# Another order of loads, lead-in projections and short steps in a hand-ordered attention kernel

## The chip, the cores and the metric

The kernel runs on the eight cores of one Trainium2 chip. The rows of the input are split over the cores, and no core waits for another. The metric is the device time of the slowest core, in microseconds, as the median of repeated executions.

## The reference

The input x has 2 x 16384 rows of 1024 values. It is normalised row by row, and two things that start from the normalised rows are added to x: a banded attention, in which each row looks at the seven rows around it, with 16 heads of 64, and a product with a ternary weight.

```python
xn = layernorm(x)
q, k, v = xn @ w_q + b_q, xn @ w_k + b_k, xn @ w_v + b_v
scores = einsum(q, k[i-3 .. i+3]) / sqrt(64)         # outside the sequence: -inf
att = softmax(scores) @ v[i-3 .. i+3]
scale = max(mean(abs(weight)), 1e-5)
ternary = clip(round(weight / scale), -1, 1)
out = x + (att @ w_o + b_o) + xn @ (ternary * scale).T
```

## The kernel before

Each core owns 4096 rows of the output and reads a few more on either side. It works on 33 **tiles** of 128 input rows (r), 34 **windows** of 122 queries with 128 keys (i), and nine **blocks** of four windows (b), for which the Q and K projections are made. An output tile t has 128 rows again.

The order on every engine is written by hand. `q.do` appends an instruction to the list of one engine, `q.dma` to that of a DMA queue (SP's or POOL's), and `q.need` puts a wait for a named earlier event ahead of what comes next on that engine. The lists run in order: whatever stands behind a wait waits too. So the order of the Python calls is the order on each engine, and moving a call moves all its instructions past their neighbours on all engines and queues that it uses.

**Lead-in.** SP loads x tiles 0 to 3 (L197); tiles 3 and 4 go into the buffers of the softmax, `sm`. VectorE takes the statistics (L204, L209), ScalarE the reciprocal root in two steps (L214, L217), VectorE normalises into `xn`, of which there are two buffers (L225). TensorE transposes a normalised tile with eight matmuls against the identity into the PSUM tile `p_a` (L255), and ScalarE copies it into the transposed store `xnt` of its block (L261). Weights are loaded and cast to bf16 by DMAs that POOL issues (L165), half a matrix (512 columns) at a time, in two parts of 512 rows. SP's load of x4 waits until the first half of w_q is there. A Q job (L283) is eight matmuls of 128x488 for 128 columns of Q of a block; column groups 0 to 3 need the first half of w_q, 4 to 7 the second. ScalarE evicts it (L291). K jobs (L301) are the same for K; ScalarE evicts them in the lead-in (L315), VectorE later (L312). In the lead-in come, in order: the eight Q jobs of block 0, with the transposes of tiles 4 to 7 between and behind them, eight Q jobs of block 1, eight K jobs of block 0, eight of block 1.

**The ternary weight** is loaded in eight pieces (L486), of which some sit in buffers that later hold `xr`, `et` and `att`. `wf_scale` sums the absolute values over the partitions with one small matmul into `p_f` (L504) and works out the thresholds on VectorE (L507 to L514); `wf_tern` makes one piece ternary with two VectorE instructions (L522, L525). Its scratch is `brow`, into which the load of b_o goes later.

**Steps.** Step s is the loop's turn for window s. In it run the front part of window n = s + 1 (scores L354 on TensorE in two halves of eight heads, mask and maximum on VectorE L369 and L376, exponentials on ScalarE L384, the weights on VectorE L391 and L397, a transposing DMA L403) and the back part of window s (attention times V, L414, evicted by ScalarE L431), the V projection of window n (L326, evicted L339), and one output tile: `f_proj` (L444), `o_proj` (L457), x plus biases on POOL (`xr_bias`, L469), the sum on VectorE (`out_add`, L474) and the store. Output tile t is computed in one step and added in the next. Steps 4 to 31 also hold two Q and two K jobs of the next block; steps 0 to 3, 32 and 33 do not. The statistics of a coming tile are taken in a step (`stats(after)`, `rstd(after)`), and normalised and transposed by DMA in the next.

## Time and profile before

| | us |
|---|---|
| runs shown: median (lowest, highest) | 704.99 (704.03, 753.69) |
| the profiled execution's own time | 706.46 |
| its span, slowest core (3) | 704.9 |
| span of the shortest core (4) | 695.1 |
| TensorE busy in that span | 646.4 (92%) |

The span is the time from the first to the last instruction of a core. The profiled execution took 1.56 us more than its span, and 1.47 us more than the median of the runs. All times below are those of core 3 unless another is named. PEclk is the TensorE clock that was granted, as a share of full speed. A row of the timeline gives the start, the duration, the engine, the program line, and in brackets how long the engine had been idle and what ended that idle time.

### The profile page before, as it was taken

How to read it: one execution, taken by the hardware profiler on the slowest of the kernel's cores; microseconds unless marked ns; L12 is line 12 of the kernel's file. 1: busy time of each engine (PE TensorE's matmuls, PEld its weight loads, DVE VectorE, ACT ScalarE, POOL GpSimd, SP SyncE). 2: the span in 40 equal slices, each digit the busy share in tenths (PEclk: the TensorE clock that was granted, in tenths of full speed). 3: DMA queues.
4: the chain of work that ended last, by engine and by line, in shares of the span. 5: the costliest groups of instructions: out<-in, count | busy, mean ns of one | idle time of the engine just before them, and what ended most of it. 6: DMA issues, size and time to landing. Idle time of an engine off the chain costs nothing.

```text
span 704.9 us, 11682 instructions; the slowest of 8 cores (695.1 to 704.9 us)
## 1 busy us (share of the span) xinstructions
PE 646.4 (92%) x3890; PEld 300.0 (43%) x3890; DVE 435.1 (62%) x533; ACT 374.7 (53%) x1418; POOL 89.0 (13%) x52
## 2 busy tenths in 40 slices
PE   1669894989999999999999999999899999999996
PEld 1234341334444444444444444444344444555542
DVE  6135579476666666666665666666666655566662
ACT  3343366355555555555555555555555555556671
POOL 1013000231111111111111111001011111111200
PEclk9989997899999999999999999999899999999998
DMA  6989975657544454566553555554453432243322
GB/s 155 214 127 326 156 123 144 128 166 180 137 126 119 127 121 128 127 127 149 129 136 90 150 135 135 135 138 117 104 95 92 110 85 80 70 135 117 91 70 81
DMA packets 129803, 91.19 MB, mean 129 GB/s; under 512 B 107856, under 2 KB 116176, under 8 KB 129744
## 3 DMA queue, kind: packets, MB, share of 16 engines
q1 hardware_dynamic: 121296, 82.05, 44.9%
q0 software_dynamic: 8448, 8.39, 8.7%
q8 instruction: 32, 0.52, 0.3%
q14 instruction: 27, 0.22, 0.1%
HBM read 55.82 MB, written 16.78 MB: 103 GB/s over the span
## 4 chain that ended last, share of the span: by engine, by line
PE 81%; DVE 6%; DMA 4%; ACT 4%; issue 3%; POOL 1%; SPq 0%; DVEq 0%; ACTq 0%; POOLq 0%
PE p_p L301 16%; PE p_f L457 15%; PE p_p L283 15%; PE p_f L444 15%; PE p_p L326 14%; PE p_a L414 3%; DMA wq_b<-wq 3%; PE p_s L354 3%; ACT sm L384 3%; DVE sm L369 1%; DMA x<-x 1%; DVE nmx L376 1%; DVE xr L474 1%; DVE bst L204 1%; DVE xn L225 1%
## 5 line engine op out<-in xcount | busy, mean ns | idle before, releaser
L384 ACT ACTIVATE sm<-sm,nmx 122x128 f32<-122x128 f32 x544 | 210.7, 392 | 30.1 <-DVE nmx L376 30.1
L469 POOL TENSOR_TENSOR xr<-xr,brow 128x1024 f32<-128x1024 f32 x32 | 76.7, 2399 | 522.9 <-DMA xr<-x 456.1
L283 PE MATMUL p_p<-xnt,wq_b 128*128 128x488 bf16 (+1 forms) x576 | 128.1, 370 | 7.0 <-DMA wq_b<-wq 5.8
L301 PE MATMUL p_p<-xnt,wk_b 128*128 128x494 bf16 (+1 forms) x576 | 126.0, 366 | 0.0
L326 PE MATMUL p_p<-wv_b,xnt 128*128 128x512 bf16 x544 | 124.8, 383 | 0.0
L291 ACT ACTIVATE qt<-p_p,bq 128x488 bf16<-128x488 f32 (+1 forms) x72 | 46.4, 645 | 141.9 <-PE p_p L283 141.8
L444 PE MATMUL p_f<-wft_b,xnt 128*128 128x512 bf16 x512 | 119.5, 388 | 2.2 <-DVE xr L474 2.2
L457 PE MATMUL p_f<-wo_b,att 128*128 128x512 bf16 x512 | 116.5, 379 | 0.0
L384 ACT ACTIVATION_READ_ACCUMULATOR sm<-sm,nmx 122x1 f32 x544 | 104.6, 192 | 0.0
L369 DVE TENSOR_TENSOR sm<-p_s,mk_sb 122x1024 f32<-122x1024 f32 x68 | 82.9, 1219 | 30.0 <-PE p_s L354 30.0
L339 ACT CAST v<-p_p 128x512 bf16<-128x512 f32 x68 | 39.0, 574 | 98.8 <-PE p_p L326 98.8
L397 DVE TENSOR_TENSOR en<-sm,rec 122x1024 bf16<-122x1024 f32 x68 | 83.3, 1226 | 12.7 <-DVE rec L391 12.5
L312 DVE TENSOR_SCALAR kt<-p_p,bias_sb 128x494 bf16<-128x494 f32 (+1 forms) x56 | 38.9, 695 | 78.6 <-PE p_p L301 78.6
L376 DVE TENSOR_REDUCE nmx<-sm 122x8 f32<-122x1024 f32 x68 | 82.9, 1220 | 7.0
L283 PEld LDWEIGHTS p_p<-xnt,wq_b 128*128 128x128 bf16 x576 | 57.3, 100 | 68.3 <-issue 14.8
L301 PEld LDWEIGHTS p_p<-xnt,wk_b 128*128 128x128 bf16 x576 | 57.0, 99 | 58.8 <-issue 3.9
L326 PEld LDWEIGHTS p_p<-wv_b,xnt 128*128 128x128 bf16 x544 | 50.9, 98 | 61.1 <-issue 2.1
L444 PEld LDWEIGHTS p_f<-wft_b,xnt 128*128 128x128 bf16 x512 | 48.4, 100 | 60.5 <-issue 7.0
L457 PEld LDWEIGHTS p_f<-wo_b,att 128*128 128x128 bf16 x512 | 46.5, 97 | 57.4 <-issue 5.1
L391 DVE RECIPROCAL rec<-den 122x8 f32<-122x8 f32 x68 | 13.1, 192 | 75.3 <-ACT sm L384 73.0
L431 ACT ACTIVATE att<-p_a,wab 128x488 bf16<-128x488 f32 (+16 forms) x98 | 48.9, 531 | 12.6 <-PE p_a L414 12.6
L474 DVE SCALAR_TENSOR_TENSOR xr<-p_f,wab,xr 128x1024 f32<-128x1024 f32 x32 | 40.9, 1278 | 12.1 <-PE p_f L457 9.5
(54 smaller groups left out, 267.2 us busy)
## 6 DMA issues: line engine op xcount, KB each, us to landing
xr<-x SPq DMA_DIRECT2D x32, 512.0 KB, 4.6
out<-xr SPq DMA_DIRECT2D x32, 512.0 KB, 3.3
x<-x SPq DMA_DIRECT2D x31, 512.0 KB, 4.3
wq_b<-wq POOLq DMA_DIRECT2D x4, 512.0 KB, 11.8
wk_b<-wk POOLq DMA_DIRECT2D x4, 512.0 KB, 11.9
xr<-wft SPq DMA_DIRECT2D x4, 512.0 KB, 10.5
wv_b<-wv POOLq DMA_DIRECT2D x4, 512.0 KB, 14.8
wo_b<-wo POOLq DMA_DIRECT2D x4, 512.0 KB, 24.9
```

The lines of the kernel that those rows point to most:

```text
L283: q.do("tensor", lambda e, k=k: e.matmul(bank[:, 0:m], w_b["wq"][:, k * H + 128 * c:k * H + 128 * c + 128], rows_of(b, k, BQ * b + 3, m), ...
L301: q.do("tensor", lambda e, k=k: e.matmul(bank[:, 0:m], w_b["wk"][:, k * H + 128 * c:k * H + 128 * c + 128], rows_of(b, k, BQ * b, m), star ...
L326: q.do("tensor", lambda e, k=k: e.matmul(bank, rows_of(b, k, TQ * i, KW), w_b["wv"][:, k * H + 512 * jh:k * H + 512 * jh + 512], start=(k ...
L369: q.do("vector", lambda e: e.tensor_tensor(heads(sm[hf]), heads(p_s), mk[0:TQ, KW * mt:KW * mt + KW][:, None, :].broadcast_to([TQ, 8, KW]) ...
L376: q.do("vector", lambda e: e.tensor_reduce(nmx[hf][0:TQ, :], heads(sm[hf]), AX.X, ALU.max, negate=True), ("nmx", i, hf))
L384: q.do("scalar", lambda e, h=h: e.activation(sm[hf][0:TQ, KW * h:KW * h + KW], sm[hf][0:TQ, KW * h:KW * h + KW], AF.Exp, bias=nmx[hf][0:TQ ...
L397: q.do("vector", lambda e: e.tensor_tensor(heads(en[hf]), heads(sm[hf]), rec[hf][0:TQ, :][:, :, None].broadcast_to([TQ, 8, KW]), ALU.mult) ...
L431: q.do("scalar", lambda e, done=done, at=at, m=m: e.activation(att[:, :].rearrange("p (c n) -> p c n", c=8, n=AR)[:, 4 * hf:4 * hf + 4, at ...
L444: q.do("tensor", lambda e, k=k, jh=jh: e.matmul(p_f[:, 512 * jh:512 * jh + 512], rows_of(b, k, KW * t + 3, KW), w_b["wft"][:, k * H + 512 ...
L457: q.do("tensor", lambda e, k=k, jh=jh, lo=lo: e.matmul(p_f[:, 512 * jh:512 * jh + 512], att[:, lo:lo + KW], w_b["wo"][:, k * H + 512 * jh: ...
L469: q.do("gpsimd", lambda e: e.tensor_tensor(xr[t % NR][:, :], xr[t % NR][:, :], brow[:, :], ALU.add), ("xrb", t))
L474: q.do("vector", lambda e: e.scalar_tensor_tensor(xr[t % NR][:, :], p_f[:, :], wab[:, 12:13], xr[t % NR][:, :], ALU.mult, ALU.add), ("out" ...
```

## The change

Five things change in the lists.

1. The load of w_q's first half is split: POOL issues its first part when x1 has landed and its second when x2 has. The second half moves behind the landing of x6, ahead of w_k.
2. The transposes of the lead-in alternate between two PSUM tiles, `p_a` and the first bank of `p_f`; each waits for the copy of the tile two before. The small matmul of `wf_scale`, which also writes `p_f`, waits for the copy of tile 7.
3. Four Q jobs of block 0 come first, with the statistics of tiles 4 to 7 from the second on; then four of block 1, the other four of block 0, the other four of block 1.
4. `wf_scale` and the first two `wf_tern` move from between the last two K jobs of block 0 to behind the first two of block 1. The exponentials of window 0 go in groups of two, three and three over the remaining K jobs.
5. In steps without Q and K jobs (0 to 3 and 32) both V evictions stand ahead of the exponentials, the eviction of the first half of attention ahead of the exponentials of the next window's first half, `out_add` between the two masks, and normalising behind both. At the end of step 0 come, behind both transposes of window 1, the load of b_o and three loads of `xr`.

The lists of steps 4 to 31 are the same on every engine and queue, and so is step 33.

```diff
@@ -143,7 +143,8 @@
         wab = sb("wab", 16, F32)
         p_p, p_s, p_f = ps("p_p", 512 * NP), ps("p_s"), ps("p_f")
         p_a = ps("p_a", 512)
-        p_t = p_a[:, :].bitcast(BF16)
+
+        p_t = [p_a[:, :].bitcast(BF16), p_f[:, 0:512].bitcast(BF16)]
 
         wf32 = ([xr[k][:, :] for k in range(NR)]
                 + [xnt[2][:, 2 * H * k:2 * H * k + 2 * H].bitcast(F32) for k in range(2)]
@@ -159,9 +160,9 @@
             return xnt[b % 3][:, lo:lo + n]
 
 
-        def weight_load(n, half):
+        def weight_load(n, half, parts=(0, 1)):
             cols = slice(512 * half, 512 * half + 512)
-            for k in range(2):
+            for k in parts:
                 q.dma("gpsimd", f"{n}{half}", lambda e, k=k: e.dma_start(
                     w_b[n][:, 4 * k * H:(4 * k + 4) * H].rearrange("p (c n) -> p c n", c=4, n=H)[:, :, cols],
                     w_h[n][512 * k:512 * k + 512, cols].rearrange("(c p) n -> p c n", c=4, p=128)),
@@ -245,22 +246,22 @@
                   ("xnt", b, r))
             xn_read[r].append(("xnt", b, r))
 
-        t_last = []
+        t_last = {}
 
         def xn_by_pe(r, *blocks):
             q.need("tensor", ("xn", r), "idm")
-            if t_last:
-                q.need("tensor", t_last[-1])
+            if r >= 2:
+                q.need("tensor", t_last[r - 2])
             for c in range(8):
                 q.do("tensor", lambda e, c=c: e.transpose(
-                    p_t[:, KW * c:KW * c + KW], xn[r % 2][:, 128 * c:128 * c + 128], idm[:, :]),
+                    p_t[r % 2][:, KW * c:KW * c + KW], xn[r % 2][:, 128 * c:128 * c + 128], idm[:, :]),
                     ("txn", r) if c == 7 else None)
             xn_read[r].append(("txn", r))
             for b in blocks:
                 q.need("scalar", ("txn", r))
                 q.do("scalar", lambda e, b=b: e.copy(
-                    region_at(b, r), p_t.rearrange("p (c n) -> p c n", c=8, n=KW)), ("xnt", b, r))
-                t_last.append(("xnt", b, r))
+                    region_at(b, r), p_t[r % 2].rearrange("p (c n) -> p c n", c=8, n=KW)), ("xnt", b, r))
+                t_last[r] = ("xnt", b, r)
 
 
         jobs = [0]
@@ -500,7 +501,7 @@
             q.need("vector", *[("wabs", k) for k in range(8)])
             q.do("vector", lambda e: e.tensor_reduce(
                 wab[:, 8:9], wab[:, 0:8], AX.X, ALU.add), "wsum")
-            q.need("tensor", "wsum")
+            q.need("tensor", "wsum", t_last[7])
             q.do("tensor", lambda e: e.matmul(
                 p_f[:, 0:1], ones[:, :], wab[:, 8:9], start=True, stop=True), "wtot")
             q.need("vector", "wtot")
@@ -550,9 +551,10 @@
         for r in (1, 2, 3):
             x_load(r)
         constant_load()
+        q.need("gpsimd", ("x", 1))
+        weight_load("wq", 0, (0,))
         q.need("gpsimd", ("x", 2))
-        weight_load("wq", 0)
-        weight_load("wq", 1)
+        weight_load("wq", 0, (1,))
         q.need("sync", ("w", "wq", 0))
         x_load(4)
         consts()
@@ -568,18 +570,22 @@
         for r in (5, 6, 7):
             x_load(r)
         q.need("gpsimd", ("x", 6))
+        weight_load("wq", 1)
         weight_load("wk", 0)
         weight_load("wk", 1)
         xn_by_pe(3, 0, 1)
-        for c in range(8):
+        for c in range(4):
             q_job(0, c)
-            if c in (3, 5, 6, 7):
-                r = {3: 4, 5: 5, 6: 6, 7: 7}[c]
-                stats(r)
-                rstd(r)
-                normalise(r)
-                if r >= 5:
-                    xn_by_pe(r - 1, 1)
+            if c >= 1:
+                stats(3 + c)
+                rstd(3 + c)
+                normalise(3 + c)
+            if c >= 2:
+                xn_by_pe(2 + c, 1)
+        stats(7)
+        rstd(7)
+        normalise(7)
+        xn_by_pe(6, 1)
         xn_by_pe(7, 1)
         q.need("sync", ("w", "wk", 0))
         for k in range(8):
@@ -599,31 +605,31 @@
             for j, k in terns[lo:hi]:
                 wf_tern(j, k)
 
-        for c in range(8):
-            q_job(1, c)
+        for b, c in ([(1, c) for c in range(4)] + [(0, c) for c in range(4, 8)]
+                     + [(1, c) for c in range(4, 8)]):
+            q_job(b, c)
         for c in range(8):
             k_job(0, c, "scalar")
-            if c == 6:
-                wf_scale()
-                some_terns(0, 2)
         scores(0, 0)
         mask_max(0, 0)
         k_job(1, 0, "scalar")
+        k_job(1, 1, "scalar")
+        wf_scale()
+        some_terns(0, 2)
         scores(0, 1)
         mask_max(0, 1)
         some_terns(2, 4)
-        for c in range(1, 8):
+        for c in range(2, 8):
             k_job(1, c, "scalar")
-            exps(0, (c - 1) // 4, range(2 * ((c - 1) % 4), 2 * ((c - 1) % 4) + 2))
-            if c == 4:
+            exps(0, (c - 2) // 3, ((0, 1), (2, 3, 4), (5, 6, 7))[(c - 2) % 3])
+            if c == 5:
                 weights(0, 0)
                 some_terns(4, 6)
-        exps(0, 1, range(6, 8))
-        weights(0, 1)
         v_job(0, 0)
         v_evict(0, 0)
         v_job(0, 1)
         v_evict(0, 1)
+        weights(0, 1)
         e_transpose(0, 0)
         e_transpose(0, 1)
 
@@ -634,36 +640,34 @@
             r = first_tile(b) + 1 + s % BW if b < NB else NL
             return r if b < NB and r <= last_tile(b) else None
 
-        def late_terns():
-            some_terns(6, 8)
-            q.need("sync", "wft")
-            q.dma("sync", "bo", lambda e: e.dma_start(brow[:, :], bo_h[:, :]), "bo")
-            xr_load(0)
-            xr_load(1)
+        def layer_norm_step(s):
+            b, r = 2 + s // BW, stats_of_step(s)
+            if r is not None:
+                if s == 0:
+                    stats(r)
+                    rstd(r)
+                normalise(r)
+                if s % BW == 0:
+                    xn_by_dma(b, r - 1)
+                xn_by_dma(b, r)
+                if r + NX < NL:
+                    x_load(r + NX)
+
+        def output_step(s):
+            before = tile_of.get(s - 1)
+            if before is not None:
+                out_add(before)
+                store(before)
 
         for s in range(NW):
             b, w = divmod(s, BW)
             n = s + 1
-            t, before = tile_of.get(s), tile_of.get(s - 1)
-            r, after = stats_of_step(s), stats_of_step(s + 1)
+            t = tile_of.get(s)
+            after = stats_of_step(s + 1)
             qk = b >= 1 and b + 1 < NB
-            if before is not None:
-                out_add(before)
-                store(before)
-            if s == 0:
-                stats(r)
-                rstd(r)
-            if r is not None:
-                normalise(r)
-                if w == 0:
-                    xn_by_dma(b + 2, r - 1)
-                xn_by_dma(b + 2, r)
-                if r + NX < NL:
-                    x_load(r + NX)
-            if t is not None and t + 2 < NO:
-                xr_load(t + 2)
-            if t is not None and t >= 1:
-                xr_bias(t)
+            if qk or n == NW:
+                output_step(s)
+                layer_norm_step(s)
             if qk:
                 for c in (2 * w, 2 * w + 1):
                     q_job(b + 1, c)
@@ -673,23 +677,35 @@
                 mask_max(n, 0)
                 v_job(n, 0)
                 v_evict(n, 0)
-                exps(n, 0)
+                if qk:
+                    exps(n, 0)
                 v_job(n, 1)
                 v_evict(n, 1)
+                if not qk:
+                    output_step(s)
                 scores(n, 1)
                 mask_max(n, 1)
+                if not qk:
+                    layer_norm_step(s)
+            if t is not None and t + 2 < NO and t >= 1:
+                xr_load(t + 2)
+            if t is not None and t >= 1:
+                xr_bias(t)
             if after is not None:
                 stats(after)
-            if n < NW:
+            if qk and n < NW:
                 weights(n, 0)
-            if s == 0:
-                late_terns()
             att_v(s, 0)
             att_evict(s, 0)
+            if not qk and n < NW:
+                exps(n, 0)
+                weights(n, 0)
             if n < NW:
                 e_transpose(n, 0)
             if t is not None:
                 f_proj(t)
+            if s == 0:
+                some_terns(6, 8)
             if n < NW:
                 exps(n, 1, range(4))
             att_v(s, 1)
@@ -701,6 +717,11 @@
             if n < NW:
                 weights(n, 1)
                 e_transpose(n, 1)
+            if s == 0:
+                q.need("sync", "wft")
+                q.dma("sync", "bo", lambda e: e.dma_start(brow[:, :], bo_h[:, :]), "bo")
+                for k in range(3):
+                    xr_load(k)
             if t == 0:
                 bias_row()
                 xr_bias(0)
```

TensorE, the start of the program, before (x tiles 0 to 7 are transposed by L255; `xnt0` and `xnt1` are the transposed stores of blocks 0 and 1; L283 is Q, eight matmuls to a job).

```order
L255 MATMUL p_a<-idm_sb,xn0 128x128 x8
L255 MATMUL p_a<-idm_sb,xn1 128x128 x8
L283 MATMUL p_p<-xnt0,wq_b 128x488 x48
L255 MATMUL p_a<-idm_sb,xn0 128x128 x8
L283 MATMUL p_p<-xnt0,wq_b 128x488 x8
L255 MATMUL p_a<-idm_sb,xn1 128x128 x8
L283 MATMUL p_p<-xnt0,wq_b 128x488 x8
L255 MATMUL p_a<-idm_sb,xn0 128x128 x8
L255 MATMUL p_a<-idm_sb,xn1 128x128 x8
L283 MATMUL p_p<-xnt1,wq_b 128x488 x64
```

The same stretch after.

```order
L256 MATMUL p_a<-idm_sb,xn0 128x128 x8
L256 MATMUL p_f<-idm_sb,xn1 128x128 x8
L284 MATMUL p_p<-xnt0,wq_b 128x488 x24
L256 MATMUL p_a<-idm_sb,xn0 128x128 x8
L284 MATMUL p_p<-xnt0,wq_b 128x488 x8
L256 MATMUL p_f<-idm_sb,xn1 128x128 x8
L256 MATMUL p_a<-idm_sb,xn0 128x128 x8
L256 MATMUL p_f<-idm_sb,xn1 128x128 x8
L284 MATMUL p_p<-xnt1,wq_b 128x488 x32
L284 MATMUL p_p<-xnt0,wq_b 128x488 x32
L284 MATMUL p_p<-xnt1,wq_b 128x488 x32
```

Before, eight Q jobs (64 matmuls) stood behind the last transpose, now twelve (96).

ScalarE, steps 0 and 1, before (L339 evicts V, L384 are exponentials, L431 evicts attention, L214 and L217 are the two steps of the reciprocal root).

```order
L339 CAST v0<-p_p 128x512 x2
L214 ACTIVATE mv0<-mv0,cst 128x1
L217 ACTIVATE mv0<-mv0,cst 128x1
L339 CAST v1<-p_p 128x512
L384 ACTIVATE sm0,den0<-sm0,nmx0 122x128 x8
L339 CAST v1<-p_p 128x512
L431 ACTIVATE att<-p_a,wab 128x4x122
L384 ACTIVATE sm1,den1<-sm1,nmx1 122x128 x4
L431 ACTIVATE att<-p_a,wab 128x4x122
```

And after, each line number one higher.

```order
L340 CAST v0<-p_p 128x512 x2
L340 CAST v1<-p_p 128x512 x2
L215 ACTIVATE mv0<-mv0,cst 128x1
L218 ACTIVATE mv0<-mv0,cst 128x1
L432 ACTIVATE att<-p_a,wab 128x4x122
L385 ACTIVATE sm0,den0<-sm0,nmx0 122x128 x8
L385 ACTIVATE sm1,den1<-sm1,nmx1 122x128 x4
L432 ACTIVATE att<-p_a,wab 128x4x122
```

The V evictions and the eviction of attention's first half now precede the exponentials of window 1, and that eviction stands behind the reciprocal root of tile 8.

VectorE, the same steps, before (L391 and L397 weight window 0, L204 to L225 normalise tile 8, L369 and L376 are mask and maximum of window 1).

```order
L391 RECIPROCAL rec1<-den1 122x8
L397 TENSOR_TENSOR en1<-sm1,rec1 122x1024
L204 BN_STATS bst0<-x2 128x6 x2
L209 BN_AGGR mv0<-bst0 128x2
L225 TENSOR_SCALAR xn0<-x2,mv0 128x1024
L369 TENSOR_TENSOR sm0<-p_s,mk_sb 122x1024
L376 TENSOR_REDUCE nmx0<-sm0 122x8
L369 TENSOR_TENSOR sm1<-p_s,mk_sb 122x1024
L376 TENSOR_REDUCE nmx1<-sm1 122x8
```

And after.

```order
L392 RECIPROCAL rec1<-den1 122x8
L398 TENSOR_TENSOR en1<-sm1,rec1 122x1024
L370 TENSOR_TENSOR sm0<-p_s,mk_sb 122x1024
L377 TENSOR_REDUCE nmx0<-sm0 122x8
L370 TENSOR_TENSOR sm1<-p_s,mk_sb 122x1024
L377 TENSOR_REDUCE nmx1<-sm1 122x8
L205 BN_STATS bst0<-x2 128x6 x2
L210 BN_AGGR mv0<-bst0 128x2
L226 TENSOR_SCALAR xn0<-x2,mv0 128x1024
```

Statistics and normalising of tile 8 moved from ahead of the two masks to behind them.

## Rows read from the trace of the kernel before

**Rows 1.** The page's first line.

```profile
span 704.9 us, 11682 instructions; the slowest of 8 cores (695.1 to 704.9 us)
```

**Rows 2.** Cores: span of each and its mean granted TensorE clock.

```profile
core 3: 704.9 us, clock 0.974
core 6: 702.8 us, clock 0.972
```

**Rows 3.** Timeline, core 3, lead-in: start, us, engine, line, out<-in, count [idle before <-releaser].

```profile
1.06 0.40 SPq L197 DMA_DIRECT2D x<-x  x1
5.10 1.29 DVE L204 BATCH_NORM_STATS2 bst<-x 128x6 f32<-128x512 f32 x2 [1.58 <-DMA x<-x]
9.53 1.29 DVE L204 BATCH_NORM_STATS2 bst<-x 128x6 f32<-128x512 f32 x2 [2.83 <-DMA x<-x]
11.36 3.22 POOL L165 DMA_DIRECT2D wq_b<-wq  x4 [10.66 <-DMA x<-x]
22.81 0.33 SPq L197 DMA_DIRECT2D sm<-x  x1
31.58 1.28 DVE L204 BATCH_NORM_STATS2 bst<-sm 128x6 f32<-128x512 f32 x2 [13.37 <-DMA sm<-x]
47.33 1.01 PE L255 MATMUL p_a<-idm_sb,xn 128*128 128x128 bf16 x8 [2.66 <-DVE xn L225]
56.74 6.98 PE L283 MATMUL p_p<-xnt,wq_b 128*128 128x488 bf16 x33
```

**Rows 4.** Timeline, core 6, the same stretch.

```profile
30.96 1.29 DVE L204 BATCH_NORM_STATS2 bst<-sm 128x6 f32<-128x512 f32 x2 [13.62 <-DMA sm<-x]
47.09 3.41 PE L283 MATMUL p_p<-xnt,wq_b 128*128 128x488 bf16 x8 [1.25 <-ACT xnt L261]
```

**Rows 5.** Windows, core 3: us; busy PE, PEld, DVE, ACT, POOL (count); PEclk, DMA share, GB/s.

```profile
14.00:22.80 8.80, 3.03 (x24) 2.32 (x24) 3.93 (x8) 5.14 (x9) 0.58 (x1) 1.00 1.10 143
49.59:65.00 15.41, 15.41 (x64) 6.78 (x65) 7.32 (x6) 4.68 (x7) 1.04 (x2) 0.85 1.04 306
78.57:97.14 18.57, 15.86 (x81) 7.13 (x81) 14.97 (x16) 9.94 (x32) 0.00 (x0) 0.91 1.07 160
97.14:138.29 41.15, 28.02 (x162) 12.20 (x161) 29.42 (x38) 21.82 (x90) 1.59 (x1) 0.83 0.63 133
138.29:166.96 28.67, 24.38 (x162) 10.86 (x162) 21.16 (x25) 17.90 (x78) 11.34 (x5) 1.00 0.57 157
166.96:675.55 508.59, 505.39 (x3107) 235.62 (x3105) 325.51 (x389) 286.01 (x1133) 63.75 (x27) 0.99 0.47 118
675.55:705.00 29.45, 21.69 (x129) 9.23 (x128) 12.27 (x12) 9.43 (x38) 0.00 (x0) 0.90 0.27 81
```

**Rows 6.** Windows, core 4, the eight Q jobs of block 1.

```profile
43.99:60.16 16.17, 16.17 (x65) 6.95 (x66) 8.83 (x8) 4.67 (x7) 3.04 (x5) 0.81 1.00 315
```

**Rows 7.** Timeline, core 3, VectorE, steps 0 and 1.

```profile
77.06 0.16 DVE L507 TENSOR_SCALAR wab<-p_f 128x1 f32<-128x1 f32 x1 [8.85 <-PE p_f L504]
...
118.61 1.22 DVE L369 TENSOR_TENSOR sm<-p_s,mk_sb 122x1024 f32<-122x1024 f32 x1
```

**Rows 8.** Timeline, core 3, TensorE from the K jobs of block 1 to step 2.

```profile
83.45 0.40 PE L354 MATMUL p_s<-kt,qt 64*128 64x128 bf16 x8 [2.71 <-DVE sm L369]
...
111.37 0.62 PE L414 MATMUL p_a<-et,v 128*64 128x122 bf16 x8 [4.91 <-ACT att L431]
...
119.98 0.40 PE L354 MATMUL p_s<-kt,qt 64*128 64x128 bf16 x8 [2.40 <-DVE sm L369]
125.12 0.62 PE L414 MATMUL p_a<-et,v 128*64 128x122 bf16 x8 [4.75 <-ACT v L339]
...
143.19 0.40 PE L354 MATMUL p_s<-kt,qt 64*128 64x128 bf16 x8 [0.94 <-DVE sm L369]
```

**Rows 9.** DMA issues: line, queue, count, KB each, median us from issue to landing.

```profile
wo_b<-wo POOLq DMA_DIRECT2D x4, 512.0 KB, 24.9
brow<-bo SPq DMA_DIRECT2D x1, 512.0 KB, 3.9
```

## The prediction

> **What bounds the kernel now.** I read the page's first line and the cores first. The span is 704.9 us on core 3 [rows 1], core 6 ends 2.1 us earlier [rows 2], so a gain has to appear on several cores to appear in the time. Then the windows, which split the span at TensorE's instructions and give each engine's busy time in every stretch [rows 5]. In the 508.59 us of steps 4 to 31 TensorE is busy 505.39 us at a granted clock of 0.99: TensorE bounds that part, and none of the five edits reaches it. The other stretches differ. Steps 2 and 3 take 28.67 us with 24.38 busy, the two stretches from the first scores to step 2 (18.57 and 41.15 us) have 15.86 and 28.02 busy, and the last 29.45 us have 21.69. There the kernel is a set of short chains between engines, and the timeline says which wait ends last. In the lead-in it is the chain from x4's load to the last transposed tile [rows 3]: x4's load is issued at 22.81, its statistics begin at 31.58 after 13.37 us of idle VectorE, and block 1's Q jobs begin where the window of 15.41 us does, at 49.59. In steps 0 and 1 VectorE works through a queue from 77.06 to the mask of window 2 at 118.61 [rows 7], and TensorE's waits of 4.91, 2.40 and 4.75 us are for ScalarE's eviction of attention, VectorE's mask and ScalarE's eviction of V [rows 8].
>
> **Lead-in.** (a) POOL issued w_q at 11.36 when x2 had landed; x1 was there at 9.53, where VectorE's wait for it ends [rows 3]. The first part is now issued some 1.8 us sooner. (b) From 14.00 to 22.80 the DMAs moved 143 GB/s [rows 5], 1.26 MB. The first half of w_q is two loads of 512 KB, 1.05 MB, so 0.21 MB belonged to the second half, which now comes later: 1.5 us at that rate. SP's load of x4 thus goes out at 22.81 - 1.8 - 1.5 = 19.5. (c) Its price before was 8.8 us to the statistics (22.81 to 31.58), beside the second half of w_q. The bound below is x0, with nothing beside it: issue 1.06, statistics 5.10, 4.0 us [rows 3]. Now x4 has only x5 to x7 beside it, which follow on the same queue; I take 4.5 us, near x0, and keep 4.0 and 8.8 for the range. Statistics of x4 begin at 24.0. (d) From there to block 1's first Q job passed 16.1 us on core 6 (30.96 to 47.09) [rows 4] and 18.0 on core 3 (31.58 to 49.59), where Q jobs between the transposes had to wait for the second half of w_q. No such job stands there now: 16.1, first Q job at 40.1. The second PSUM tile I cost at nothing. 16.1 us for four tiles is 4 us each, and a transpose with its copy takes 2.3 (47.33 to 49.59) [rows 3], so that one tile was already free in time; were they nearer together, it would save at most that. (e) Behind it stand twelve jobs instead of eight. Eight took 15.41 us with a granted clock of 0.85 [rows 5], between the two levels of 1.2 and 2.4 GHz. At full speed 33 matmuls take 6.98 us [rows 3], 1.7 us for a job of eight. Four more: 15.4 + 6.8 = 22.2, so the K jobs begin at 62.3 instead of 65.0: **2.7 us gained**. The second half of w_q, issued behind x6, is needed four jobs after the first, near 49; w_k near 62.
>
> For the clock the rows say this: ahead of block 1's Q jobs core 3 had done two short transposes and waited (2.66 us ahead of the last) [rows 3], and then 15.41 us came at 0.85 [rows 5]; core 4 had 16.17 us at 0.81 [rows 6]. After the change the transposes of tiles 4 to 7 stand even more alone, so the start can cost 0.8 us more. The Trainium skill's page TensorE: Matmul & The Clock Gate, section Part 4: PE-mode transpose, says that transposes do not count as busy for the clock. By that rule the gain would be 1.9 instead of 2.7 us; I keep 2.7, since both cores' rows already have transposes in front.
>
> **Steps 0 and 1**, from scores of window 0 (78.57) to those of window 3 (138.29), 59.72 us, the sum of two windows [rows 5]. Removed at once are the wait of 2.71 us for the mask between the two halves of window 0 [rows 8], since two K jobs now lie between, and the wait for V's eviction, 4.75, since both V evictions precede the exponentials. But VectorE's queue stays. From its first threshold to the mask of window 2 it took 41.55 us (77.06 to 118.61) [rows 7], nearly all of it work: it is busy 29.42 of the second window's 41.15 and 14.97 of the first one's 18.57 [rows 5]. That queue began 1.5 us before the first scores and now begins about 0.5 us after them. It loses about 1 us of waiting for the reciprocal root of tile 8, which stands behind the masks now. The mask of window 2 is reached 0.5 + 41.55 - 1.0 = 41.0 us after the first scores, against 40.0 before, and TensorE's second half of scores of window 2, 1.2 us of mask later, at 42.3 against 41.4 (119.98). Its attention for window 1 follows at 42.7, where it stood at 46.55 (125.12) behind V's eviction. From there to 138.29 are 13.17 us, unchanged: 55.8 instead of 59.7, **3.9 us gained**. TensorE will still stand some 6 us ahead of the second half of window 0's attention, because ScalarE's eviction of the first half is now behind the root of tile 8, and 5 us ahead of the scores of window 2. The three xr loads and b_o moved past SP's transposes land while TensorE is in the output projection of tile 0, which covers them.
>
> **Steps 2 and 3.** TensorE idles 28.67 - 24.38 = 4.29 us in four waits, for masks (0.94 the first) and for evictions of attention's first half [rows 5, 8]. The eviction now precedes the eight exponentials and the mask precedes `out_add`. I leave 1.1 us of the four, and charge 0.2 for block 2's first Q job, since tile 11 is normalised behind the masks: **3.0 us gained**. All or none of the four gone are the bounds, 4.3 and 0. **Steps 4 to 31 and 33:** the same lists, nothing. **Step 32:** of the 7.76 us of idle in the last window (29.45 - 21.69), one eviction wait, about 0.6 us, goes; the weights of window 33 and the last sum keep the rest.
>
> **The sum.** 2.7 + 3.9 + 3.0 + 0.6 = 10.2 us on core 3: 694.7. Core 6, where no Q job had waited for w_q, has 2 us less in (d) and 702.8 - 8.4 = 694.4. The slowest of several such equal cores is taken 0.8 us higher: a span of 695.5. The execution took 1.56 us more than its span, and its time lay 1.47 above the median of the runs shown, so the median is **695.6 us**.
>
> **Rivals.** *B, x4 lands no sooner.* All eight cores load at once and x5 to x7 go out with x4, another 1.5 MB. If x4 needs 8.8 us again, statistics begin at 28.3, the first Q job at 44.4 and K at 66.6: the four jobs moved behind the transposes cost more than the earlier load gives, and the lead-in loses 1.6 us instead of gaining 2.7. Time 699.9. For it speaks the DMA share of 1.10 in the loads' window [rows 5], against it that w_q is out of the way. *C, VectorE does not set the pace.* If its queue loses its idle time as well, the scores of window 2 stand no 2.40 us and come 39.0 instead of 42.3 after the first; and of the 28.02 us busy at 0.83 [rows 5] some 1.6 are given back when the output projection of tile 0 starts at full clock: 4.9 us more, 690.7. *D, slower: b_o.* Its load now stands behind the second transpose of window 1 on SP, about 42 us after the first scores, and VectorE adds it to the bias row 10 us later (the 13.17 us above less the output projection, 16 matmuls or 3.4 us). Before it took 3.9 us, while w_o's loads took 24.9 [rows 9]. If it falls among transfers like these, it lands 15 us late; POOL's bias add, `out_add`, and the mask queued behind it wait, and the time is 710. It decides from 10 us on. *E, nothing in the steps:* the waits only change their names in steps 0 to 3, leaving 2.7 + 0.6: 702.5.
>
> **Chances and range.** My forecast 0.62, with 692 to 698.5 of its own (x4 at its lower bound -0.5, no idle in steps 2 and 3 -1.1, two us of steps 0 and 1; above it the clock's 0.8 and 2 us there). B 0.16, C 0.12, D 0.04, E 0.06. The range reaches to C and past B: 690 to 701.5, which leaves out D, E and the ends. About 2% (14.1 us) is what a measurement of this kernel can tell from no change, so faster needs less than 690.9: half of C and a little of the forecast, 0.08. Slower needs more than 719, D with a worse price: 0.02. Within: 0.90.
>
> **What would show it.** Right: POOL's first load of w_q near 9.6, x4's load near 19.5 and its statistics near 24, Q of block 1 near 40, K near 62; 55.8 us from the first scores to those of window 3, with waits of 6 and 5 us at the places named; 25.5 us for steps 2 and 3, and 508.6 for steps 4 to 31. Wrong: x4 at 28 or later (B), a wait of TensorE for VectorE at window 2 below 2 us (C), POOL waiting for `brow` (D), the four waits of steps 2 and 3 as long as before (E).

## The result, and the profile after

The changed kernel takes 697.76 us (median of four runs, 697.11 to 698.24), against 704.03 and 704.99 for the kernel before; executions of 712 us and more, in which the cores of a die ran at a lower granted clock, are left out of every comparison here. The ratio is 0.9904, with an interval of 0.988 to 0.9927; measured again beside the experiments it was 0.9892 (0.9878 to 0.9906). That is 1.0% faster, some 7 us, where the prediction had 9.4 us and 695.6. The time lies in the predicted range and the gain below the 2% that the chances were cut at, but it is 2.2 to 2.6 us short and does not come from where the sum put it.

The page's first line and three of its cores (span and mean granted clock), after, against [rows 1, 2]:

```profile
span 696.7 us, 11673 instructions; the slowest of 8 cores (692.3 to 696.7 us)
core 2: 696.7 us, clock 0.973
core 3: 692.7 us, clock 0.978
core 6: 693.6 us, clock 0.975
```

Core 3, on which the prediction was worked out, gained 12.2 us, more than the 10.2 forecast, and core 6 9.2, where 8.4 had been worked out. The slowest core is another one now, core 2, which had taken 699.5 before and gained 2.8 only.

Windows of core 3 after (us from the start; length; busy time of PE, PEld, DVE, ACT and POOL with counts; granted clock, DMA share, GB/s), cut at the same instructions as [rows 5] but for the last cut: the twelve Q jobs, first scores to those of window 3, steps 2 and 3, steps 4 to 31, the rest. The last cut lies at the V projection of window 33 (L327), where [rows 5] cut at the scores just ahead of it.

```profile
40.51:62.17 21.66, 21.66 (x97) 9.84 (x98) 8.44 (x7) 7.34 (x11) 2.69 (x4) 0.91 1.05 272
75.59:131.66 56.07, 41.96 (x244) 19.21 (x244) 45.68 (x59) 31.32 (x121) 1.59 (x1) 0.88 0.76 148
131.66:156.90 25.24, 24.14 (x162) 10.75 (x162) 20.50 (x25) 18.10 (x78) 7.74 (x4) 1.00 0.54 142
156.90:664.21 507.31, 504.11 (x3114) 235.46 (x3112) 326.19 (x389) 285.81 (x1133) 66.33 (x28) 1.00 0.48 120
664.21:692.70 28.49, 21.55 (x124) 9.05 (x120) 11.95 (x12) 9.53 (x38) 0.00 (x0) 0.94 0.28 83
```

Scores to scores take 56.07 us (predicted 55.8, before 59.72), steps 2 and 3 take 25.24 (25.5, before 28.67), and their idle time is 1.10 us, the value left standing in the sum. Steps 4 to 31, whose lists are the same, took 507.31 us to that V projection. Before it stood here on core 3:

```profile
675.88 3.63 PE L326 MATMUL p_p<-wv_b,xnt 128*128 128x512 bf16 x16
```

From 166.96 that is 508.92, so 1.6 us went in these steps, which was not predicted.

TensorE's waits of core 3 in steps 0 to 3 after, against [rows 8]; between them VectorE's normalising of tile 8 and its mask of window 2, against [rows 7]:

```profile
99.60 0.40 PE L355 MATMUL p_s<-kt,qt 64*128 64x128 bf16 x8 [2.28 <-DVE sm L370]
105.62 0.81 DVE L226 TENSOR_SCALAR xn<-x,mv 128x1024 bf16<-128x1024 f32 x1 [0.88 <-ACT mv L218]
106.22 0.62 PE L415 MATMUL p_a<-et,v 128*64 128x122 bf16 x8 [5.88 <-ACT att L432]
116.38 1.22 DVE L370 TENSOR_TENSOR sm<-p_s,mk_sb 122x1024 f32<-122x1024 f32 x1
117.75 0.61 PE L355 MATMUL p_s<-kt,qt 64*128 64x128 bf16 x8 [5.95 <-DVE sm L370]
142.65 1.89 PE L458 MATMUL p_f<-wo_b,att 128*128 128x512 bf16 x8 [0.65 <-ACT att L432]
149.55 3.61 PE L445 MATMUL p_f<-wft_b,xnt 128*128 128x512 bf16 x16 [0.46 <-DVE xr L475]
```

The mask begins 40.8 us after the first scores (predicted 41.0), with waits of 5.88 and 5.95 us where 6 and 5 were forecast. The wait of 4.75 us for V's eviction is gone. Of the four waits in steps 2 and 3 before, [rows 8] show the first, of 0.94 us; the other three, on core 3 before:

```profile
148.97 0.40 PE L414 MATMUL p_a<-et,v 128*64 128x122 bf16 x8 [1.49 <-ACT att L431]
157.50 0.40 PE L354 MATMUL p_s<-kt,qt 64*128 64x128 bf16 x8 [0.52 <-DVE sm L369]
163.14 0.41 PE L414 MATMUL p_a<-et,v 128*64 128x122 bf16 x8 [1.34 <-ACT att L431]
```

All four are gone. The two waits after, 0.65 and 0.46 us, are new ones at other places: for an eviction of attention in the middle of the output projection, and for `out_add` ahead of `f_proj`.

The lead-in of core 2, after, against [rows 3]:

```profile
9.42 0.91 POOL L166 DMA_DIRECT2D wq_b<-wq  x1 [8.72 <-DMA x<-x]
21.25 0.33 SPq L198 DMA_DIRECT2D sm<-x  x1
26.41 1.28 DVE L205 BATCH_NORM_STATS2 bst<-sm 128x6 f32<-128x512 f32 x2 [9.17 <-DMA sm<-x]
40.40 1.01 PE L256 MATMUL p_f<-idm_sb,xn 128*128 128x128 bf16 x8 [2.55 <-DVE xn L226]
```

Its window of the twelve Q jobs:

```profile
42.65:65.35 22.70, 22.70 (x97) 10.08 (x97) 6.10 (x5) 7.34 (x11) 0.00 (x0) 0.87 1.05 256
```

The K jobs of core 2 begin at 65.35 us. Before they began at 60.10 there, and on the slowest core at 65.00.

x4's load and its statistics on core 0 before, then on core 3 after:

```profile
18.53 0.33 SPq L197 DMA_DIRECT2D sm<-x  x1
27.51 1.29 DVE L204 BATCH_NORM_STATS2 bst<-sm 128x6 f32<-128x512 f32 x2 [10.98 <-DMA sm<-x]
20.27 0.33 SPq L198 DMA_DIRECT2D sm<-x  x1
23.86 1.29 DVE L205 BATCH_NORM_STATS2 bst<-sm 128x6 f32<-128x512 f32 x2 [6.45 <-DMA sm<-x]
```

Before, the load went out at 22.6 to 22.9 us on cores 1, 3, 5 and 6, but at 18.5 to 21.2 on the other four; after, at 19.0 to 21.3 on all eight.

So the start of the K jobs on all eight cores is the number to follow. In this table it is their first, mean and last over the cores, beside four means over the cores: when x4's load goes out, when its statistics begin, the time from the first scores to step 4 (steps 0 to 3), and the time from step 4 to TensorE's end. Each row is one profiled execution.

| kernel | K jobs begin: first, mean, last | x4's load | x4's statistics | first scores to step 4 | step 4 to end |
|---|---|---|---|---|---|
| before | 59.4, 61.6, 65.0 | 21.1 | 29.9 | 88.0 | 533.1 |
| the change | 62.2, 63.2, 65.4 | 20.2 | 24.4 | 81.7 | 531.1 |
| the change again | 60.6, 62.5, 64.3 | 19.9 | 24.1 | 81.5 | 531.4 |
| lead-in of the change alone | 61.0, 62.8, 64.6 | 19.7 | 24.0 | 88.8 | 532.0 |
| steps of the change alone | 59.2, 60.9, 62.8 | 20.9 | 29.5 | 81.4 | 531.2 |
| change with old loads | 66.4, 68.0, 70.3 | 21.3 | 30.1 | 81.4 | 531.4 |
| x4, x5 early, old order of Q | 54.2, 56.1, 57.5 | 2.9 | 17.0 | 81.2 | 531.1 |
| x4, x5 early, change's order of Q | 60.0, 61.0, 62.4 | 2.9 | 16.6 | 81.5 | 531.2 |

Fewer things moved than the edit suggests. The lead-in starts the K jobs 0.9 to 1.5 us later on the mean of the cores. The core that is last differs from trace to trace, the mean less: in six traces with the lead-in of before (the two above and four of the kernels below) it lies at 60.9 to 61.7 us, in the three with the change's at 62.5 to 63.2. Steps 0 to 3 give 6.3 us on the mean, and step 4 to the end some 2, of which the edit of step 32 accounts for some 0.5.

### The profile page after: what moved, and what is told of

The parts are those of the page before. It is cut to its first block, busy times and chain, and to the rows that moved or that the text cites. A ratio compares the mean times of both kernels' runs of the same rounds, so it can differ in the third digit from the quotient of the medians.

```text
span 696.7 us, 11673 instructions; the slowest of 8 cores (692.3 to 696.7 us)
## 1 busy us (share of the span) xinstructions
PE 645.0 (93%) x3890; PEld 300.1 (43%) x3890; DVE 434.5 (62%) x533; ACT 374.5 (54%) x1418; POOL 88.1 (13%) x52
## 4 chain that ended last, share of the span: by engine, by line
PE 84%; DVE 5%; ACT 3%; DMA 3%; issue 3%; SPq 0%; DVEq 0%; ACTq 0%; POOLq 0%
PE p_p L284 16%; PE p_f L445 16%; PE p_f L458 15%; PE p_p L302 15%; PE p_p L327 15%; PE p_a L415 3%; PE p_s L355 3%; ACT sm L385 2%; DMA wq_b<-wq 1%; DMA x<-x 1%; DVE sm L370 1%; DVE brow L523 1%; DVE wft_b L526 1%; DVE bst L205 1%; DMA sm<-x 1%
## 5 line engine op out<-in xcount | busy, mean ns | idle before, releaser
L327 PE MATMUL p_p<-wv_b,xnt 128*128 128x512 bf16 x544 | 124.7, 383 | 0.0
L302 PE MATMUL p_p<-xnt,wk_b 128*128 128x494 bf16 (+1 forms) x576 | 123.2, 361 | 0.0
L327 PEld LDWEIGHTS p_p<-wv_b,xnt 128*128 128x128 bf16 x544 | 50.9, 98 | 61.0 <-issue 2.1
```

What stands on the lines that cost most here:

```text
L302: q.do("tensor", lambda e, k=k: e.matmul(bank[:, 0:m], w_b["wk"][:, k * H + 128 * c:k * H + 128 * c + 128], rows_of(b, k, BQ * b, m), star ...
L327: q.do("tensor", lambda e, k=k: e.matmul(bank, rows_of(b, k, TQ * i, KW), w_b["wv"][:, k * H + 512 * jh:k * H + 512 * jh + 512], start=(k ...
```

## The experiments

**The change again, its lead-in alone, its steps alone, its old loads.** The lead-in alone and the steps alone cut the program at the K jobs of block 0: the lead-in of the change with the steps of before, and the other way round. The last kernel undoes the loads alone, by this edit of the change:

```diff
-        q.need("gpsimd", ("x", 1))
-        weight_load("wq", 0, (0,))
         q.need("gpsimd", ("x", 2))
-        weight_load("wq", 0, (1,))
+        weight_load("wq", 0)
+        weight_load("wq", 1)
...
         q.need("gpsimd", ("x", 6))
-        weight_load("wq", 1)
         weight_load("wk", 0)
```

> The changed kernel once more, beside the others of this call. Theory 1 (the edit of the lead-in earns nothing on the slowest core, the order of the short steps earns all): 697 to 699 us, K jobs of block 0 beginning between 62 and 65.5 us over the cores, 81 to 83 us from the first scores to step 4. Theory 2 (the prediction's terms hold on the slowest core, and the trace of the change caught a late core): K jobs near 62.3 on nearly all cores, 695 to 696 us.

> The change's loads, its two PSUM tiles and its order of Q jobs; everything from the K jobs of block 0 on as before. Theory 1: four Q jobs (6.6 us) moved behind the transposes cost what the earlier x4 (5.5 us on average) gives: K jobs at 62 to 65.5, within 1 us of the kernel before, 704 to 706 us. Theory 2: K jobs 2.7 us earlier than on the slowest core before, 702.3 us.

> The lead-in as before, the K jobs of block 1, steps 0 to 3 and step 32 in the order of the change. Theory 1: as fast as the whole change or up to 1.5 us faster, 696 to 698 us. Theory 2: the whole change is 2.7 us faster than this one, 700.5 us where the change has 697.8.

> The change with the loads of w_q in their old order (both halves behind x2), so x4 is again read beside the second half of w_q, and twelve Q jobs still stand behind the transposes. Theory 1: x4's statistics 4 to 5.5 us later on every core, first scores as much later, the change plus 4 to 5.5 us: 702 to 703. Theory 2: the same mechanism, plus 4.4 us. Rival: x4 is late for another reason than the second half of w_q, and the time stays within 1.5 us of the change.

Measured against the kernel before: the change 0.9892 (697.42 us), the lead-in alone **1.0015** (1.0006 to 1.0024), the steps alone **0.9874** (0.9858 to 0.9889; 695.53 us), old loads 0.9964 (0.9952 to 0.9977; 702.73 us). Theory 2 falls: the lead-in is worth nothing alone (1 us lost), and the change is slower with it than without, by 1.9 us of the medians, 0.4 more than Theory 1 allowed. Old loads cost 5.3 us, as both theories had it: x4's earlier statistics are real (24.1 against 30.1 us on the mean), and they are eaten by the four jobs that the change also moves behind the transposes. The lead-in alone also lost some 2.5 us in steps 0 and 1 on three cores (90.6 to 90.8 us from first scores to step 4 instead of 88), where TensorE waited for a transposing DMA. On core 3:

```profile
124.93 0.62 PE L415 MATMUL p_a<-et,v 128*64 128x122 bf16 x8 [6.31 <-DMA et<-en]
```

In the change the same place shows no such wait; what held that DMA was not tried. So the total of the lead-in alone holds this loss too; that the lead-in earns nothing rests on the change against the steps alone and on the start of the K jobs.

**x4 and x5 early.** This kernel has the steps of the change. Its lead-in keeps the old loads of w_q and the old order of Q jobs, but loads x4 with the first tiles and x5 when its buffer is free.

```diff
-        for r in (1, 2, 3):
+        for r in (1, 2, 3, 4):
             x_load(r)
...
-        q.need("sync", ("w", "wq", 0))
-        x_load(4)
...
-        for r in (5, 6, 7):
+        x_load(5)
+        q.need("sync", ("w", "wq", 0))
+        for r in (6, 7):
             x_load(r)
...
+        stats(4)
+        rstd(4)
+        normalise(4)
+        xn_by_pe(4, 1)
         for c in range(8):
             q_job(0, c)
```

> Steps as in the change. Lead-in: w_q's two halves and the eight Q jobs of block 0 ahead of block 1's as before, but x4 is loaded right behind x3 and x5 as soon as its buffer is free, neither waiting for w_q; x6 and x7 still wait for its first half. Theory 1 (what holds the lead-in is the chain of the four tiles x4 to x7, about 4 us each, that starts only when x4 has landed behind w_q): two of the four tiles go through it while w_q is loaded, Q of block 1 begins near 40 instead of 44 to 48, K of block 0 at 55 to 57 instead of 59 to 63, 4 to 5 us less than with the steps alone: 690 to 692 us. Rival (bytes: all of x and w_q has to be in anyway): w_q's first half lands as much later as x4 and x5 land earlier, K at 60 to 63, 695 to 697 us.

Measured 690.10 us, ratio **0.9788** (0.9774 to 0.9803), 5.4 us below the steps alone. Its timeline on core 3 has x5's load, the statistics of x4, those of x6, and block 1's first Q jobs, and its window of those eight jobs the clock:

```profile
15.29 0.33 SPq L197 DMA_DIRECT2D x<-x  x1
16.77 1.28 DVE L204 BATCH_NORM_STATS2 bst<-sm 128x6 f32<-128x512 f32 x2
32.83 1.28 DVE L204 BATCH_NORM_STATS2 bst<-x 128x6 f32<-128x512 f32 x2 [2.56 <-DMA x<-x]
43.31 13.39 PE L283 MATMUL p_p<-xnt,wq_b 128*128 128x488 bf16 x64 [1.36 <-ACT xnt L261]
```

```profile
43.31:56.53 13.22, 13.22 (x64) 6.26 (x65) 1.93 (x2) 4.67 (x7) 0.00 (x0) 1.00 1.09 226
```

Theory 1 holds for the time, not for its path. Q of block 1 begins at 43, not 40, since x6 came at 32.8. But the eight jobs take 13.22 us at a granted clock of 1.00, where they took 15.41 at 0.85 [rows 5]: now Q jobs of block 0 stand ahead of the last transpose too, and TensorE waits only 1.36 us ahead of block 1. K begins 4.8 us sooner than with the steps alone (56.1 against 60.9 on the mean): 2.8 by Q's earlier start (42.9 against 45.7), and 2.0 by this shorter time of the eight jobs.

**The same early loads with the change's order of Q jobs.** This kernel is the change with x4 and x5 early. Against the one above it differs in more than the order: it keeps the change's loads of w_q and its two PSUM tiles.

> The whole change, with x4 and x5 loaded early as in the run with K jobs near 56 us, but with the change's order of Q jobs (four of block 0, then twelve behind the transposes) and its later load of w_q's second half. Theory 1 (what the change's order of Q jobs costs is its four jobs, 6.6 us, behind the last transpose, less the gap that TensorE would have had ahead of it): Q of block 1 begins near 37 to 39 instead of 43, K of block 0 at 58 to 61 instead of 56, 2 to 4 us slower than the run with the old order, 692 to 694 us. Rival (with x4 and x5 early the chain is so short that the order does not matter): within 1 us of it, 690 to 691.

Ratio 0.9854 (0.982 to 0.9889), lowest run 694.85 us: by the ratios 4.7 us above the kernel with the old order, more than the 2 to 4 expected. Its twelve jobs on core 7:

```profile
40.36 22.22 PE L284 MATMUL p_p<-xnt,wq_b 128*128 128x488 bf16 x96 [1.25 <-ACT xnt L262]
```

Q of block 1 begins at 38.5 to 40.4 us, 3.5 us sooner than with the old order on the mean, but K 4.9 us later (61.0 against 56.1). Behind the transposes stand four more jobs of 1.7 us, and the twelve run at less than full clock: 22.2 us, where 13.22 for eight would make 19.8. This is the price of the change's lead-in; its order of Q jobs was not undone by itself.

**What paces steps 0 and 1.** Three kernels with the old lead-in and the change's steps take work from VectorE or put ScalarE's eviction first. The first makes the last two weight pieces ternary in 8 of 1024 columns and leaves the rest of them at zero; POOL writes these zeros in its lead-in, and its K jobs begin at 62.4 us on the mean, so its steps are what counts here. The second moves the layer norm of tile 8 and the statistics of tile 9 behind ScalarE's eviction of attention; the third gives the two pieces to POOL.

```diff
+            n = H if j < 6 else 8
             q.do("vector", lambda e: e.tensor_scalar(
-                dn, wf32[k], wab[:, 10:11], None, ALU.is_gt), ("wup", k))
+                dn[:, 0:n], wf32[k][:, 0:n], wab[:, 10:11], None, ALU.is_gt), ("wup", k))
...
             att_v(s, 0)
             att_evict(s, 0)
+            if s == 0:
+                layer_norm_step(s)
+                stats(after)
             if not qk and n < NW:
                 exps(n, 0)
...
+            if j >= 6:
+                q.do("gpsimd", lambda e: e.tensor_scalar(
+                    dnp[:, :], wf32[k], wab[:, 10:11], None, ALU.is_gt), ("wup", k))
...
```

> The lead-in as before and the steps as in the change; the last two of the eight weight pieces are made ternary in 8 of their 1024 columns only and are zero elsewhere (left out of the computation), which takes 4 us of VectorE's work out of step 0. Theory 1 (VectorE's queue sets the time from the first scores to step 2): mask of window 2 and the scores behind it 4 us earlier, TensorE's wait of 5.95 us there falls to about 2, 3.5 to 4 us from the first scores to step 4 gained. Rival (ScalarE's late eviction of attention sets it): the wait only moves, less than 1 us gained.

> The lead-in as before and the steps as in the change, but in step 0 ScalarE evicts the first half of window 0's attention ahead of the reciprocal root of tile 8 instead of behind it. TensorE's wait of 5.9 us ahead of the second half of that attention should fall to about 1. Theory 1 (VectorE's queue paces): the wait ahead of window 2's second half of scores grows by as much, 0 to 0.5 us gained from the first scores to step 4. Rival (ScalarE's eviction paces): 4 to 5 us gained.

> The lead-in as before and the steps as in the change, but the last two pieces of the weight are made ternary by POOL, in three instructions each, beside VectorE. Theory 1: VectorE's queue is 4 us shorter, 3.5 to 4 us gained from the first scores to step 4, if POOL's work does not slow VectorE's. Rival: POOL's six instructions slow VectorE's beside them or come too late for the projection of tile 0; nothing gained, or up to 5 us lost.

Ratios 0.9846 (0.9829 to 0.9862), 0.9863 (0.9846 to 0.9879) and 0.9917 (0.9902 to 0.9931), beside 0.9874 for the steps alone. From first scores to step 4, on the mean of the cores, the first took 78.9 us (81.4 for the steps alone), the second 81.1, the third 84.5. TensorE's wait ahead of window 2's second half of scores, core 3, with the shortened pieces, and VectorE's wait ahead of that mask:

```profile
116.32 0.40 PE L355 MATMUL p_s<-kt,qt 64*128 64x128 bf16 x8 [3.87 <-DVE sm L370]
113.44 0.20 DVE L392 RECIPROCAL rec<-den 122x8 f32<-122x8 f32 x1 [1.08 <-ACT sm L385]
```

And with the eviction first, both waits:

```profile
99.47 0.40 PE L414 MATMUL p_a<-et,v 128*64 128x122 bf16 x8 [1.72 <-DMA et<-en]
114.61 0.61 PE L354 MATMUL p_s<-kt,qt 64*128 64x128 bf16 x8 [9.21 <-DVE sm L369]
```

Shortening the pieces gave 2.5 us, less than the 3.5 to 4 expected. Their four instructions still took 1.0 us of the 4.1, and VectorE then waited 1.08 us for ScalarE's exponentials, where it had not waited with the steps alone; the mask of window 2 came 1.9 us sooner. Taking 4.2 us off the other wait (5.88 to 1.72) gave 0.3: the next wait grew by 3.4 (5.82 to 9.21). So VectorE's queue sets the end, as the prediction had it, but only until ScalarE's exponentials do. POOL's help went the rival's way. VectorE's instructions beside it, on core 2:

```profile
80.81 1.94 DVE L537 SCALAR_TENSOR_TENSOR wft_b<-et,wab,brow 128x1024 bf16<-128x1024 f32 x1
96.17 2.61 DVE L534 TENSOR_SCALAR brow<-xr,wab 128x1024 bf16<-128x1024 f32 x1
```

They took 1.28 and 0.75 us without POOL's work, and TensorE's wait ahead of window 1's second half of scores was 8.23 us on core 2, where the steps alone had 2.27 on core 3.

**The scale earlier.** Steps of the change, old lead-in, but the scale and four pieces where VectorE idles.

```diff
             k_job(0, c, "scalar")
+            if c == 2:
+                wf_scale()
+                some_terns(0, 4)
...
         k_job(1, 1, "scalar")
-        wf_scale()
-        some_terns(0, 2)
         scores(0, 1)
```

> The lead-in as before and the steps as in the change, but the scale of the weight and its first four ternary pieces come behind the third K job of block 0, where VectorE idles 12.6 us, instead of behind the second K job of block 1; the other four pieces follow two by two where the change has two and two earlier ones. Nothing is left out. Theory 1 (VectorE's queue sets the time of steps 0 and 1): some 10 us of its work leave that queue, TensorE's waits for masks in steps 0 and 1 nearly vanish, 81.4 us from the first scores to step 4 fall to 72 to 75, 687 to 689 us. Rival (ScalarE's exponentials and the root of tile 8 set it): 78 to 80, 693 to 694.

Measured 690.03 us, ratio **0.9786** (0.9767 to 0.9805); first scores to step 4 took 75.0 us on the mean (74.0 to 76.4). Theory 1 holds, at the weak end of what it expected: 6.4 us less than with the steps alone, and a time 1 us above its 687 to 689. VectorE's first threshold, and TensorE's waits up to step 2, core 3:

```profile
64.63 0.16 DVE L507 TENSOR_SCALAR wab<-p_f 128x1 f32<-128x1 f32 x1 [3.51 <-PE p_f L504]
100.40 0.62 PE L414 MATMUL p_a<-et,v 128*64 128x122 bf16 x8 [5.31 <-ACT att L431]
109.94 0.40 PE L354 MATMUL p_s<-kt,qt 64*128 64x128 bf16 x8 [2.74 <-DVE sm L369]
```

The wait of 2.28 us is gone, and that ahead of window 2's second half of scores is 2.74 us instead of 5.82 with the steps alone; that of 5.31 us for ScalarE's eviction stays. The change had moved these very calls the other way, behind the first scores.

**The step without an output tile**, and **all together**. The first edit puts the exponentials behind attention's eviction in that step; the second kernel joins early x4 and x5, the scale behind the seventh K job, the eviction first, and this edit.

```diff
-                if qk:
+                if qk and t is not None:
                     exps(n, 0)
...
-            if not qk and n < NW:
+            if n < NW and not (qk and t is not None):
                 exps(n, 0)
                 weights(n, 0)
```

> The lead-in as before and the steps as in the change, but in the one later step without an output tile (near 490 us) ScalarE evicts the first half of attention ahead of the eight exponentials of the next window, as the change does in short steps. Theory 1 (the wait of 3.2 us of TensorE there also costs clock behind it, so that from step 4 to the end takes 530 to 533.4 us by core): the wait falls to about 1, the granted clock behind it stays 1.00 on every core, 528 to 529 us from step 4 to the end, 2 to 3.5 us less than with the steps alone. Rival (the lower clock comes without the wait too): 1 to 2 us less.

> Everything that the runs point to: x4 and x5 loaded early, the order of the lead-in as before, the steps as in the change, the scale and two ternary pieces behind the seventh K job of block 0, attention's eviction ahead of the root of tile 8, and ahead of the exponentials in the later step without a tile. Theory 1: 690 us of the kernel with x4 and x5 early, less 4 to 6 us in steps 0 and 1 (VectorE's queue begins some 5 us sooner) and 2 to 3 us behind the step without a tile: 681 to 684 us. Rival: the pieces win nothing together, since the scale delays the mask of window 0: 688 to 690.

The first gave 0.9871 (0.9854 to 0.9887), nothing beside 0.9874; from step 4 to the end it took 530.4 us on the mean instead of 531.2, and 528 to 529 on one core only. Its waits on core 1:

```profile
487.31 0.41 PE L414 MATMUL p_a<-et,v 128*64 128x122 bf16 x8 [0.91 <-ACT att L431]
495.14 2.59 PE L301 MATMUL p_p<-xnt,wk_b 128*128 128x494 bf16 x8 [2.35 <-ACT qt L291]
```

The wait fell to 0.91, and one of 2.35 us came four rows later, for Q's eviction behind the moved exponentials; together they are as long as the old 3.20. Neither theory had that. All together measured **687.55 us**, ratio 0.9752 (0.9738 to 0.9767), 10 us below the change. It missed the 681 to 684 expected: first scores to step 4 took 78.8 us on the mean, 2.4 less than with early tiles alone where 4 to 6 were expected. VectorE's first threshold on core 3:

```profile
68.49 0.16 DVE L507 TENSOR_SCALAR wab<-p_f 128x1 f32<-128x1 f32 x1 [2.70 <-PE p_f L504]
```

The first scores stand at 70.00 there, 1.5 us later; with the scale behind the third K job they stood at 72.81, 8.2 us behind the first threshold. In the change VectorE's queue begins 0.6 us behind the first scores, with window 0's mask. So its queue began 2.1 us sooner here, and not the 5 expected. That this is the whole reason was not tried.

## Why the prediction was right, and where it failed

**The step that failed is the lead-in's gain of 2.7 us: x4's load going out 3.3 us sooner, terms (a) and (b), and the carrying of core 3's gain to all cores by "the slowest of several such equal cores is taken 0.8 us higher".** The cores were not equal. Terms (a) and (b) were worked out on core 3, where the load had gone out late, at 22.81 us. On the mean of the cores it went out 0.9 us sooner (21.1 to 20.2), and on core 0 2.0 us later. Its price to the statistics fell as foreseen, from 8.8 to 4.1 us. So x4's statistics come 5.5 us sooner on the mean (29.9 to 24.4), and the four jobs moved, of 1.7 us each, take 6.8: K begins 1.5 us later on the mean (0.9 in the repeat), and on the slowest core at 65.35 instead of 65.00. The slowest core ended 4.0 us above core 3, not 0.8. The steps alone, 1.9 us faster than the change, show the same without any one core. Two signs stood ahead of the prediction: its sentence on core 6, 2 us less gain there (8.2 by its own terms, where it has 8.4), and core 4 in [rows 6], whose K jobs began at 60.16, 4.8 us ahead of core 3's. That row was read for the clock alone.

On core 3 itself the lead-in came out as forecast, in part by luck. x4's load went out at 20.27 (19.5 predicted) and took 3.59 us to the statistics (4.5): two misses of 0.8 and 0.9 that cancel. Q of block 1 began at 40.51 (40.1), its twelve jobs took 21.66 us (22.2) and K began at 62.17 (62.3).

**x4's load** (4.5 us taken, 4.0 and 8.8 as ends) took 3.2 to 5.2 us over the eight cores. Rival B did not come.

**The clock.** The eight jobs at 0.85 cost 2.2 us more than the same eight at 1.00 with early tiles (15.41 against 13.22). That TensorE's work ahead of them sets this price is argued from the order of the jobs; no run varies it alone. The extra 0.8 us that the prediction allowed for at the start is not seen on core 3, where twelve jobs took 21.66 us (22.2 forecast); on core 2, with 22.70, 0.5 us of it shows. The Trainium skill's page TensorE: Matmul & The Clock Gate, section Part 4: PE-mode transpose, by which transposes do not count as busy for the clock as other matmuls do, spoke for it. No run here tells the transposes from the waits between them.

**The second PSUM tile** cost and gave nothing that shows: in the change's lead-in on core 2 the last transposes wait for VectorE's normalising (2.55 us), not for a copy. It was not undone by itself.

**Steps 0 and 1** (3.9 predicted) gave 3.65 on core 3. The mask of window 2 came when forecast, but not by the term named: VectorE still waits 0.88 us for the root of tile 8, and what left its queue ahead of that mask is the normalising of tile 9, 0.8 us, which the sum had not counted. That VectorE's queue sets the pace was shown by the scale earlier and the eviction first; the pieces shortened show that ScalarE's exponentials are close behind. **Steps 2 and 3** (3.0) gave 3.43: the 1.10 us of idle time left agree with the sum, but they are two new waits, and not what remained of the four. **Step 32** gave some 0.5 (0.6): the last 24.55 us of core 3, from the V projection of window 33 on, became 24.01. Rivals C, D and E did not come: the wait at window 2 was 5.95 us, b_o landed 4.9 us behind its issue, and the four waits went.

**Steps 4 to 31** (nothing predicted) gave 1.6 us on core 3 with equal lists. All of it lies behind the wait of 3.20 us in the step without a tile (177.1 us from there to the V projection of window 33, then 175.6), where the granted clock was higher, as shown below. From slowest core to slowest core (3 before, 2 after) the two profiled spans differ by 8.2 us: 6.7 from the K jobs to step 4, 0.5 in the last steps and 1.3 of that clock, less 0.35 of lead-in; the medians differ by 7. The forecast came as near as it did partly by luck: the clock, which it did not count, made up for a part of the lead-in.

## What to carry to other kernels

Work a term out on every core whose state differs, not on the slowest alone: a slowest core's lateness is partly what that run dealt it, and an edit that gives up the early cores' time buys nothing. Where an edit shortens a chain and puts other work behind it, ask first whether the chain can be started earlier without that work: here loading two tiles ahead of the weight gained 5 us with the lead-in that the change gave up, and 2 to 3 us with the change's. And when an engine's queue sets the pace, move its work into its own idle time upstream (6.4 us); putting another engine first (0.3 us) or a helper beside it (3 us lost) did not do it.

## What the runs showed of the hardware

One and the same wait of 3.20 us of TensorE, near 490 us in every core, was followed by three different mean clocks in the next 10 us. Windows of core 3 and core 4 before, and of core 3 after:

```profile
498.74:508.74 10.00, 10.00 (x44) 4.18 (x46) 4.73 (x8) 5.30 (x21) 0.00 (x0) 0.71 0.50 97
491.78:501.78 10.00, 9.84 (x59) 4.71 (x61) 7.28 (x11) 5.77 (x22) 0.00 (x0) 1.00 0.50 92
488.64:498.64 10.00, 10.00 (x55) 4.53 (x56) 6.10 (x10) 5.19 (x21) 0.00 (x0) 0.86 0.50 91
```

From step 4 to the V projection of window 33, with the same lists, the three took 508.9, 506.1 and 507.3 us. Before, seven of eight cores were at 0.71 to 0.73; after, five at 0.83 to 0.86, two at 0.70 and one at 1.00. The lead-in alone, whose lists from the K jobs on are those of before, had two cores at 0.71 to 0.73 and six at 0.83 to 0.85. What decides between them was not tried, nor whether the shorter steps have a part in it.

The cores that lost most there lost less later. In the change, its repeat and the steps alone, the stretch from the V projection of window 33 to TensorE's end took 22.3 us on all ten cores at 0.69 to 0.71, and 24.0 on 13 of the other 14; on core 3 after, the last `f_proj` ran 5.30 us there, and on core 1, one of the ten, 3.61.

POOL's elementwise work made two of VectorE's instructions beside it longer, from 0.75 to as much as 2.61 us and from 1.28 to 1.94. Others kept their time beside it: the mask, which reads PSUM, 1.21 us, and the maximum and the weights of a window, which read SBUF alone, 1.22 and 1.23.
